# Softmax denominators of token tile 3 from a sum over key tiles made on VectorE, with a newly ordered step list

### What is the reference?

```python
x = x + attention(layernorm(x))             # 16 heads of 32, one shared key/value head, causal
x = x + smooth_quant_gated_mlp(layernorm(x), w, d)   # int8, scales from column and row maxima
x = x + routed_lora_ffn(layernorm(x))       # shared gate/up/down weights, rank-8 adapters

# in attention:
scores = q @ k.T * 32**-0.5                 # [head, query, key], masked above the diagonal
attn = softmax(scores, axis=-1)             # exp(s - max) / sum over keys of exp(s - max)
out = (attn @ v) @ out_w.T + out_b
```

### Which lines change?

For token tile 3 the ones product is left out of each unit. VectorE adds the four exponentiated key tiles of a head group into a new buffer `summed` (two buffers, used in turn): three additions of [128, 512] for each head group, 12 in all (`add`). One set of four ones matmuls for each head group reads that sum (`denom`), 4 sets where there were 16. An exponential that reuses a `probs` buffer also waits for the additions that read it, and `sums` also waits for `denom`. The list of steps is another one from the middle of attention up to the start of the feed-forward part, the numbers of `fill` among it; the first three `max` steps stand in another order too.

```diff
--- before.py
+++ after.py
...
+SUMMED = (3,)
+ADDS = [(qt, u) for qt in SUMMED for u, (g, kt) in enumerate(SCORE_UNITS[qt]) if kt < qt]
+ADD_COUNT = {unit: n + 1 for n, unit in enumerate(ADDS)}
+GROUP_COUNT = {(qt, g): n + 1 for n, (qt, g) in enumerate((qt, g) for qt in SUMMED for g in range(HEADS // GROUP))}
 SCORES_BEFORE = [sum(len(u) for u in SCORE_UNITS[:qt]) for qt in range(TT + 1)]
...
-values.2.6 context.2.0 ln2_norm.1 xmax.1 sums.2.1 values.2.7 values.2.8 values.2.9 load.1 values.2.10
-wmax_of.0 turn2.1 scores.3.1 scores.3.2 scores.3.3 turn_w.0 turned2.1 values.2.11 context.2.1 values.3.0
-split_context.2.0 values.3.1 split_context.2.1 wmax_of.1 values.3.2 scores.3.4 scores.3.5 wmax_of.2 values.3.3
-scores.3.6 out.2 turned_w.0 turn_w.1 ln2_stats.2 turn_w.2 scores.3.7 turned_w.1 scores.3.8 wmax_of.3
-ln2_norm.2 sums.3.0 turn_w.3 values.3.4 values.3.5 turned_w.2 turned_w.3 values.3.6 load.2 values.3.7
-scores.3.9 scores.3.10 scores.3.11 values.3.8 scores.3.12 scores.3.13 values.3.9 values.3.10 turn2.2
-scores.3.14 scores.3.15 values.3.11 context.3.0 values.3.12 values.3.13 values.3.14 xmax.2 sums.3.1
-values.3.15 turn_d.0 split_context.3.0 context.3.1 turn_d.2 out.3 turned2.2 xp split_context.3.1 fill.11
-dmax_of.0 load.3 fill.5 dmax_of.2 fill.23 turn2.3 wmax fill.4 turned2.3 fill.26 s_rows.0 turned_d.0 load.4
-fill.25 fill.4 ln2_stats.3 ln2_norm.3 xmax.3 amax.0 fill.10 s_cols.0 fill.8 rowmax.0.0 split.1.0 split.1.1
-split.1.2 split.1.3 rowmax.0.1 fill.6 q_rows.0.0 turned_d.2 fill.15 quantise_x.0.0 quantise_x.0.1
-quantise_x.0.2 quantise_x.0.3 load.5 split.2.0 fill.16 quantise.0 q_rows.0.1 fill.9 split.2.1 split.2.2
-fill.10 w_rows.0 product split.2.3 undo.0 fill.23 undo.1 turn_a.0 turn_a.2 undo.2 undo.3 gated_a.0 gated_a.2
-turned_a.0 turned_a.2 amax.1 s_cols.1 split.3.0 fill.3 split.3.1 split.3.2 split.3.3 s_rows.1 fill.15
-rowmax.1.0 fill.7 fill.13 q_rows.1.0 rowmax.1.1 quantise_x.1.0 quantise_x.1.1 quantise.1 undo2 q_rows.1.1
-ln3_stats.0 ln3_stats.1 fill.16 w_rows.1 product2 fill.6 ln3_norm.0 fill.30 ln3_norm.1 fill.12 fill.42 turn3.0
...
+ln2_norm.1 context.2.0 values.2.6 values.2.7 add.3.1 scores.3.1 load.1 scores.3.2 values.2.8 values.2.9
+add.3.2 xmax.1 values.2.10 wmax_of.0 values.2.11 sums.2.1 turn2.1 add.3.3 scores.3.3 turn_w.0 context.2.1
+split_context.2.0 wmax_of.1 values.3.0 turned2.1 split_context.2.1 scores.3.4 add.3.5 scores.3.5 turn_w.1
+turned_w.0 values.3.1 scores.3.6 values.3.2 values.3.3 wmax_of.2 denom.3.0 add.3.6 out.2 ln2_stats.2 add.3.7
+wmax_of.3 turned_w.1 turn_w.2 values.3.4 ln2_norm.2 load.2 scores.3.7 turn_w.3 values.3.5 values.3.6 sums.3.0
+scores.3.8 turned_w.2 values.3.7 turned_w.3 denom.3.1 scores.3.9 add.3.9 scores.3.10 add.3.10 scores.3.11
+scores.3.12 add.3.11 values.3.8 values.3.9 scores.3.13 turn2.2 values.3.10 add.3.13 values.3.11 add.3.14
+values.3.12 scores.3.14 denom.3.2 context.3.0 scores.3.15 add.3.15 values.3.13 turn_d.0 load.3 values.3.14
+values.3.15 xmax.2 denom.3.3 sums.3.1 split_context.3.0 turn_d.2 context.3.1 out.3 fill.11 fill.25 dmax_of.0
+dmax_of.2 turned2.2 split_context.3.1 turned2.3 wmax turn2.3 turned_d.0 fill.12 ln2_stats.3 ln2_norm.3 fill.20
+s_rows.0 fill.30 fill.6 xmax.3 fill.13 amax.0 s_cols.0 split.1.0 split.1.1 split.1.2 load.4 split.1.3
+q_rows.0.0 rowmax.0.0 turned_d.2 fill.17 quantise_x.0.0 fill.15 quantise_x.0.1 quantise_x.0.2 rowmax.0.1
+quantise_x.0.3 xp split.2.0 fill.16 load.5 split.2.1 q_rows.0.1 split.2.2 fill.10 quantise.0 fill.18 w_rows.0
+product split.2.3 undo.0 fill.23 undo.1 undo.2 undo.3 turn_a.0 gated_a.0 gated_a.2 turned_a.0 turned_a.2
+amax.1 s_cols.1 split.3.0 turn_a.2 fill.3 fill.6 rowmax.1.0 rowmax.1.1 s_rows.1 fill.13 fill.17 split.3.1
+split.3.2 split.3.3 q_rows.1.0 quantise_x.1.0 fill.8 quantise.1 fill.5 q_rows.1.1 undo2 quantise_x.1.1
+ln3_stats.0 ln3_stats.1 w_rows.1 fill.22 product2 fill.3 fill.12 ln3_norm.0 fill.11 fill.18 fill.40 fill.3
...
-        attn = Region(tail, 84 * 1024)
+        attn = Region(tail, 88 * 1024)
...
-        probs = attn.take("probs", [P, PROBS, GROUP, P])
+        probs, summed = attn.take("probs", [P, PROBS, GROUP, P]), attn.take("summed", [P, 2, GROUP, P])
...
+        def adds_reading(n):
+
+            last = [ADD_COUNT[unit] for unit in ADDS if units_to(*unit) <= n or units_to(*unit) == n + 1 and SCORE_UNITS[unit[0]][unit[1]][1] == unit[0] - 1]
+            return max(last, default=0)
+
+        def add_up(eng, qt, u):
+
+            g, kt = SCORE_UNITS[qt][u]
+            n, to = units_to(qt, u), summed[:, GROUP_COUNT[qt, g] % 2, :, :]
+            first = kt == qt - 1
+            if first and GROUP_COUNT[qt, g] > 2:
+                eng.wait_ge(den_ps, GROUP_COUNT[qt, g] - 2)
+            if not first:
+                eng.wait_ge(added, ADD_COUNT[qt, u] - 1)
+            eng.wait_ge(p_exp, n)
+            eng.tensor_tensor(to, probs[:, (n - 2) % PROBS, :, :] if first else to, probs[:, (n - 1) % PROBS, :, :], ALU.add).then_inc(added, 1)
...
                 act.wait_ge(s_ps, n)
                 if n > PROBS:
                     act.wait_ge(pv_done, n - PROBS)
+                    if adds_reading(n - PROBS):
+                        act.wait_ge(added, adds_reading(n - PROBS))
                 act.activation(probs[:, (n - 1) % PROBS, :, :], bank("scores", qt, u).rearrange("p (h q) -> p h q", q=P), ACT.Exp,
                                scale=SCALE).then_inc(p_exp, 1)
...
-                for to, weights in ((av[pair % 2], v[:, kt, :]), (den[pair % 2], ones[:, :])):
+                for to, weights in ((av[pair % 2], v[:, kt, :]), (den[pair % 2], ones[:, :]))[0:1 if qt in SUMMED else 2]:
                     for c in range(GROUP):
                         mm = pe.matmul(to[HD * c:HD * c + HD, at:at + P], weights, probs[:, (n - 1) % PROBS, c, :],
                                        start=first and to is av[pair % 2], stop=(kt == 0), skip_group_check=True)
...
+            def denom(qt, g):
+                pair, at = PAIRS * qt + g // GROUPS_IN_PAIR, (g % GROUPS_IN_PAIR) * P
+                pe.wait_ge(added, ADD_COUNT[qt, g * (qt + 1) + qt])
+                for c in range(GROUP):
+                    mm = pe.matmul(den[pair % 2][HD * c:HD * c + HD, at:at + P], ones[:, :], summed[:, GROUP_COUNT[qt, g] % 2, c, :],
+                                   start=False, stop=True, skip_group_check=True)
+                mm.then_inc(den_ps, 1)
 
...
+            def add(qt, u):
+                add_up(dve, qt, u)
...
                 dve.wait_ge(pv_done, SCORES_BEFORE[qt] + (half + 1) * (qt + 1) * GROUPS_IN_PAIR)
+                if qt in SUMMED:
+                    dve.wait_ge(den_ps, GROUP_COUNT[qt, GROUPS_IN_PAIR * half + GROUPS_IN_PAIR - 1])
...
```

More of the change, by code:

```diff
@@ L70 @@
 ln1_norm.3 split_wqkv.0 fill.4 turn1.0 fill.38 fill.5 split_wqkv.1 turn1.1 turn1.2 split_wqkv.2 turn1.3
-split_wqkv.3 fill.40 q.0 kv q.1 q.2 v bulk q.3 max.0.2 max.0.1 max.0.0 max.2.7 max.0.3 max.1.6 split_wo.0
+split_wqkv.3 fill.40 q.0 kv q.1 q.2 v bulk q.3 max.0.0 max.0.1 max.0.2 max.2.7 max.0.3 max.1.6 split_wo.0
 max.1.0 rows.0 split.0.0 max.1.5 max.1.2 split.0.1 fill.15 max.2.11 max.2.5 max.1.4 max.2.13 scores.0.0
@@ L97 @@
-rowmax.1.0 fill.7 fill.13 q_rows.1.0 rowmax.1.1 quantise_x.1.0 quantise_x.1.1 quantise.1 undo2 q_rows.1.1
-ln3_stats.0 ln3_stats.1 fill.16 w_rows.1 product2 fill.6 ln3_norm.0 fill.30 ln3_norm.1 fill.12 fill.42 turn3.0
-turn3.1 split.4.0 fill.1 fill.6 fill.4 split.4.1 fill.3 fill.12 split.4.2 low_in router main.0 logits
-split.4.3 main.1 route main.2 split.5.0 split.5.1 split.5.2 split.5.3 split.6.0 split.6.1 w_turn main.3 low.0
-y load.6 split.6.2 low.1 low.2 hidden.0 split.6.3 hidden.1 low.3 main.4 split.7.0 down.0 load.9 main.5 low.4
@@ new lines @@
+ln3_stats.0 ln3_stats.1 w_rows.1 fill.22 product2 fill.3 fill.12 ln3_norm.0 fill.11 fill.18 fill.40 fill.3
+ln3_norm.1 turn3.0 turn3.1 split.4.0 fill.18 fill.6 split.4.1 split.4.2 low_in router main.0 logits split.4.3
+main.1 route main.2 split.5.0 split.5.1 split.5.2 split.5.3 split.6.0 split.6.1 w_turn main.3 low.0 y load.6
+split.6.2 low.1 low.2 hidden.0 split.6.3 hidden.1 low.3 main.4 split.7.0 down.0 load.9 main.5 low.4 hidden.2
+down.1 hidden.3 down.2 split.7.1 hidden.4 low.5 hidden.5 split.7.2 main.6 split.7.3 load.10 split.8.0 low.6
@@ L106 @@
+down.3 main.7 split.8.1 split.8.2 split.8.3 down.4 low.7 split.9.0 split.9.1 hidden.6 store.0 split.9.2 down.5
+split.9.3 main.8 down.6 low.8 split.10.0 split.10.1 hidden.7 main.9 split.10.2 hidden.8 low.9 split.10.3
+main.10 low.10 down.7 hidden.9 down.8 store.1 hidden.10 down.9 yd down.10 rank.0 rank.1
 """.split()]
@@ L289, in program @@
         m_moved = [sig(f"m_moved{qt}") for qt in range(TT)]
-        s_ps, p_exp, pv_done = sig("s_ps"), sig("p_exp"), sig("pv_done")
+        s_ps, p_exp, pv_done, added, den_ps = sig("s_ps"), sig("p_exp"), sig("pv_done"), sig("added"), sig("den_ps")
```

(4 more changed lines are left out.)

### What does the profiler show before the change?

One profiled execution on the slowest core, in us unless ns is written; L12 is line 12 of the kernel. 1 busy time (PEld: TensorE's weight loads), 2 busy tenths in 40 slices (PEclk: granted clock), 3 DMA queues, 4 the chain that ended last, 5 costly groups with the idle time before them and its releaser, 6 DMA issues.

```text
span 226.4 us, 4924 instructions; the slowest of 8 cores (224.2 to 226.4 us)
## 1 busy us (share of the span) xinstructions
PE 199.6 (88%) x1993; PEld 170.8 (75%) x1995; DVE 144.9 (64%) x297; ACT 118.2 (52%) x239; POOL 89.8 (40%) x104
## 2 busy tenths in 40 slices
PE   0989949999999999999786864889999999999993
PEld 0987739978777787877675633878999999999971
DVE  1674697799886755365569777868256654775523
ACT  3075985264616837695175966151457552963310
POOL 3450002199526220112169492722629940653000
PEclk9999995699999999999999695599999999999998
DMA  5940259500398000007798000005000046000002
GB/s 151 203 131 18 46 135 285 178 0 7 83 302 284 3 6 0 3 3 246 210 313 283 9 0 0 3 0 186 9 3 0 3 160 217 9 1 0 0 3 94
DMA packets 5451, 20.30 MB, mean 90 GB/s; under 512 B 1356, under 2 KB 1932, under 8 KB 3668
## 3 DMA queue, kind: packets, MB, share of 16 engines
q1 hardware_dynamic: 5284, 19.92, 29.6%
q10 hardware_dynamic: 144, 0.07, 0.1%
HBM read 18.05 MB, written 0.52 MB: 82 GB/s over the span
## 4 chain that ended last, share of the span: by engine, by line
PE 68%; DVE 18%; DMA 4%; issue 3%; POOL 2%; ACT 2%; SPq 1%; DVEq 0%; POOLq 0%; ACTq 0%
PE banks L721 11%; PE banks L723 10%; PE banks L722 10%; PE banks L819 9%; PE banks L784 6%; PE banks L804 4%; DMA wqkv_raw<-wqkv 4%; PE banks L909 3%; DVE qst L1065 3%; PE banks L781 3%; PE banks L802 2%; PE banks L898 2%; DVE negm L1077 1%; PE banks L989 1%; PE banks L990 1%
## 5 line engine op out<-in xcount | busy, mean ns | idle before, releaser
L909 PE MATMUL banks<-ident_bf 128*128 128x128 bf16 x492 | 34.6, 236 | 7.7 <-ACT mask_r L528 5.5
L909 PEld LDWEIGHTS banks<-ident_bf 128*128 128x128 bf16 x492 | 32.9, 107 | 9.0 <-DMA cst<-consts 5.5
L516 POOL TENSOR_TENSOR low<-raw,high 128x512 fp32r<-128x512 f32 x22 | 29.1, 1344 | 24.4 <-ACT high L659 24.3
L571 ACT ACTIVATE probs<-banks 128x512 f32<-128x512 f32 x40 | 22.3, 601 | 22.6 <-PE banks L804 18.5
L1077 DVE TENSOR_REDUCE negm<-banks 128x1 f32<-128x384 f32 (+3 forms) x44 | 25.8, 636 | 4.4 <-PE banks L784 4.2
L721 PE MATMUL banks<-xT_h,high 128*128 128x256 f32 x88 | 25.1, 285 | 0.0
L722 PE MATMUL banks<-xT_l,high 128*128 128x256 f32 x88 | 24.8, 281 | 0.0
L723 PE MATMUL banks<-xT_h,low 128*128 128x256 f32 x88 | 24.8, 281 | 0.0
L659 ACT ACTIVATE high<-raw 128x512 fp32r<-128x512 f32 (+1 forms) x33 | 19.6, 644 | 2.1 <-DMA raw<-ffn 2.0
L784 PE MATMUL banks<-kst,qst 97*128 97x384 f32 (+3 forms) x64 | 19.9, 398 | 0.0
L721 PEld LDWEIGHTS banks<-xT_h,high 128*128 128x128 f32 x88 | 16.5, 188 | 0.3 <-DVE hd L1291 0.2
(11 more groups left out here) (214 smaller groups left out, 485.2 us busy)
## 6 DMA issues: line engine op xcount, KB each, us to landing
raw<-ffn SPq DMA_DIRECT2D x11, 1060.0 KB, 9.3
wqkv_raw<-wqkv SPq DMA_DIRECT2D x2, 576.0 KB, 9.8
x<-x SPq DMA_DIRECT2D x4, 256.0 KB, 5.1
wo_raw<-wo SPq DMA_DIRECT2D x1, 1024.0 KB, 6.3
w_raw<-w SPq DMA_DIRECT2D x1, 1024.0 KB, 5.9
qst<-qst SPq DMA_DIRECT2D x3, 256.0 KB, 2.9
ga_raw<-ga SPq DMA_DIRECT2D x1, 512.0 KB
d_raw<-d SPq DMA_DIRECT2D x1, 512.0 KB, 7.2
```

The source lines that it names most:

```text
L516: pool.tensor_tensor(low[i][:, a:b], raw[i][:, a:b], high[i][:, a:b].bitcast(F32), ALU.subtract).then_inc(lo_ready, 1)
L571: act.activation(probs[:, (n - 1) % PROBS, :, :], bank("scores", qt, u).rearrange("p (h q) -> p h q", q=P), ACT.Exp, scale=SCALE).then_inc ...
L909: pe.matmul(w_turn_bank[:, 0:P], ident_bf[:, :], ident_bf[:, :], start=True, stop=True, skip_group_check=True)
```

### How fast was the old version?

| | |
|---|---|
| median of 3 runs | 229.22 us (229.18 to 230.47) |
| profiled execution, its own time | 228.27 us |
| its span | 226.4 us (cores 224.2 to 226.4) |
| TensorE matmul busy | 199.6 us (88%) |
| VectorE busy | 144.9 us (64%) |
| ScalarE busy | 118.2 us (52%) |
| GpSimd busy | 89.8 us (40%) |

### Did it help?

The kernel now needs 0.84% more time.

The changed kernel takes 231.92 us (median of 20 runs; the kernel before 229.49 us in 20 runs beside them). The ratio is 1.0084, with a 95% interval of 1.0056 to 1.0113: slower by 0.84%, where 1% faster was forecast. Some executions of either kernel are a few us longer than the rest on the cores of one die or of both, and every ratio here compares the others alone, so it is not the quotient of the two medians.

A forecast was written before the change was run, and what follows sets the result against it. TensorE was taken to bound late attention, with ScalarE close behind. Of 2.8 us removed 2.2 was counted as kept, additions fitting and fills even: 229.2 - 2.2 = 227.0 us, range 224.8 to 229.0.

The forecast's parts named there:

- TensorE sets the pace, so its saving reaches the end: Late attention, 95 to 105 us: TensorE is busy throughout; removing twelve ones sets saves 2.8 us, 2.2 us counted as kept.
- ScalarE as close behind: Same stretch, 95 to 105 us: ScalarE busy 9.1 of 10 us, so only 2.2 of 2.8 us counted as kept.
- The additions fit into VectorE's free time: Tile 3's attention: twelve additions of 0.69 us, 8.3 us, run beside exponentials; 4.2 us free from 95 to 105 us.
- The rival that the prediction named: Additions delay statistics and maxima and hold probs buffers, extra fills cost 0.7 us; ends near 230.5 us; no own chance given.
- The second half: Of the rival: 28 fills instead of 19 ahead of the weight row step cost 0.7 us; the forecast itself counted them even.
- four transposes that the new list puts ahead of the last values product: End of tile 3's attention: one of two transposing steps now runs ahead of the last products, claimed to cost nothing.

### Why was the prediction wrong?

The prediction said: the stage is paced by TensorE, 12 sets of ones matmuls of 0.24 us go, 2.8 us, of which 2.2 us reach the end; the additions fit into VectorE's free time; time 227.0 us. It came out at 231.92 us against 229.49 us. All of the difference lies between the VectorE additions behind the projections of token tiles 1 and 3: 27.6 us before, 29.7 us changed, the same on all eight cores. These are the lengths of that stretch in six kernels ("sets" are the sets of ones matmuls that make the softmax denominators, "additions" the sums on VectorE that replace them, and the list is the order of all steps), at the full clock of TensorE unless said otherwise:

| | a ones product in each unit | 12 of 16 sets out, no additions made | 12 sets out, with the additions |
|---|---|---|---|
| the old list of steps | 27.6 (before) | 27.7 | 30.9 (two cores; 31.1 to 32.5 on six with a lower clock) |
| the new list of steps | 30.7 | 28.6 | 29.7 (changed) |

**The main cause.** The 2.6 to 2.8 us taken from TensorE shortened nothing as measured, and in another order of the last steps some 1.0 us by an estimate, so they did not pay for what it took to get rid of them. In the old list, with 12 sets left out and the additions not even made, the stretch is 27.7 us against 27.6 us and the kernel takes 0.998 (0.993 to 1.003) of its time. To serve the additions the list was changed, which without them costs 0.9 us (27.7 to 28.6), and the additions themselves cost 1.1 us (28.6 to 29.7). Together that is 0.1 + 0.9 + 1.1 = 2.1 us, the whole loss. How it is shared between the first two terms depends on the trial kernel in the old list, whose last denominators stand behind eight transposes of 1.0 us in all. Without that it might have taken 26.7 us (an estimate, not run); then leaving the sets out is worth 0.9 us and the new list costs 1.9. The end of tile 3's last values product, counted on core 0 from tile 1's addition, agrees with it: 21.9 us before, 20.8 with the sets left out in the old list, 22.9 in the new list without additions, 23.3 changed.

**The step that failed first: "TensorE sets the pace, so its saving reaches the end".** TensorE was busy in 10.00 of 10 us of this stage, and ScalarE in 7.9 to 9.1 depending on the window. The prediction named ScalarE as close behind and took 0.6 us off for it. What is kept of the 2.8 us is nothing as measured and some 1.0 us by that estimate, not 2.2. With the 12 sets left out and no additions made, in the old list, TensorE waits 0.65 us ahead of tile 2's projection for the split context, which comes through VectorE, ScalarE and GpSimd; three score matmuls further on take 1.26 us up to the next product, 0.89 before, as ScalarE has to empty a PSUM bank; and ScalarE is busy for 6.12 of the 6.20 us up to the last exponential of tile 3. The last values product of tile 3 came 1.1 us earlier, and the eight transposes ahead of that kernel's last denominators used that up: TensorE then waited 1.48 us for the split of tile 3's context, 0.58 us before.

**"The additions fit into VectorE's free time": wrong.** Their length was right (0.69 us each, 8.3 us in all), their place was not. Over 10 us VectorE went from 5.68 to 9.16 us busy. Each engine runs its steps in a fixed order, so an addition also pushes back the maxima, statistics and reciprocals behind it: in the changed kernel one set of denominators waits 0.70 us for its sum, and the last group's chain is exponential, addition, addition, then, behind a maximum that adds 0.1 us, the reciprocals. In the old list the same additions cost 3.2 us (27.7 to 30.9 us, on the cores at the full clock).

**The rival that the prediction named came true in part.** It had VectorE's additions delay the maxima and hold the buffers of the exponentials, with an end near 230.5 us. The additions did cost 1.1 us. That they hold a buffer shows only in the old list with the additions, where ScalarE waits 1.6 us for one; in the changed kernel it is the denominators on TensorE that wait. The second half, extra fill matmuls ahead of the weight row step, cost nothing: from tile 3's addition to the first scaling of the quantised product is 21.5 us in every kernel, with 19 fills or with 28, since ScalarE's rounding of the operands and its copy of that row stand behind it.

**What the prediction left out: how often TensorE changes from one kind of matmul to another.** Apart from fills and transposes the prediction gave the new order of the steps no price. The new list goes to the values and denominators 13 times in this stretch, the old one 7 times. With the kernel before and only five score steps moved, so that it went there 11 times, the stretch grew from 27.6 to 28.9 us and the kernel by 0.66% (0.29 to 1.02): 0.33 us for each visit. The starts of the matmuls show where it goes. Out of the 32-column matmuls (values and denominators) the next start comes 0.33 us after that of the last set, 0.22 us within a run: 0.11 us. A score matmul that stands alone between two visits takes 0.43 us to the next start, 0.23 us within a run: 0.20 us. The Trainium skill, page "TensorEngine Tiling (Array Packing)", section "Key Properties", says that changing the tiling mode drains the engine; the trace agrees, as each delay lies between a 32-column and a 128-column matmul. It shows the delay, not the drain itself.

But rearranging the new list did not give that time back. The changed kernel with its own steps in 9 visits instead of 13 had a longer stretch, 30.3 us at the full clock: TensorE then waited 0.39 and 0.72 us for ScalarE to empty a bank and 0.49 and 0.54 us for additions. It is one arrangement, and it also moved the first reciprocals behind two more additions, so what each of its moves did is not known. How the cost of the new list divides was not settled either. Five more visits than in the old list with the sets left out would be 1.6 us, and four transposes that the new list puts ahead of the last values product, which the prediction said cost nothing, take another 0.5 us (half of the eight): both are estimates, and together they come near the 2.1 us by which that product ends later (20.8 to 22.9).

### What carries over to other kernels?

Before work is moved off an engine that shows 100% busy, leave it out altogether in a trial kernel and see what the stage then takes: here leaving out 2.8 us of matmuls shortened nothing as it was ordered, and some 1.0 us by an estimate for a better order, since another engine at 80 to 90% stood behind them. And put the trial's remaining work where it does not stand in the way of what is measured. Count what the receiving engine's in-order neighbours wait for, not its free time. And count the changes between narrow-column and full matmuls in a list of steps; 0.33 us for a visit is one and a half of the sets that were saved.

### What did the runs show of the hardware?

A change between the 128x32 matmuls of values and denominators and the full-width ones costs time that the busy share does not show. Leaving them costs a median of 0.11 us (56 places of the kernel before, all cores). A score matmul ahead of them takes 0.32 us to the next start where it follows other full-width matmuls (median of 40 places there), 0.43 us where it stands alone between two visits, and 0.23 us in a run. TensorE stands as 100% busy across all of it. Four more visits with the same work made the stretch 1.3 us and the whole kernel 0.66% longer.

The granted clock need not be the same on all cores in the same work. With the additions put into the old list, one execution shows 1.00 in the stretch on two cores (30.9 us) and a mean of 0.89 to 0.95 on six (31.1 to 32.5 us). On the core shown it fell to 0.50, which is 1.2 GHz, when TensorE had stood for 1.85 us; another core with that wait kept its clock, so the wait alone does not decide it.
